# A selective-scan kernel on one core: another order of work in the first group of units

## The edit

In the first group alone: the first two z products (of four; the others stay in the second group) are made and copied ahead of the second half of group 1's convolution, which moves to slot 2; GpSimd multiplies units 2, 3, 8 and 9 by C instead of 0, 1, 3, 8, 9, 12 and 13, and VectorE takes the other six pairs; the exponentials of units 8 to 11 come one slot earlier and the Softplus follows those of the token units in slot 8; the Silu of group 2 goes from slot 13 to 14; its convolution goes from slots 10 and 11 to 8 and 10; TensorE turns tokens ahead of group 1's x_dbl, in slot 6.

```diff
-FIRST_LATER_STAGES = {"copy x_dbl": 6, "u0": 6, "u1": 7, "take u0": 7, "take u1": 8, "softplus": 9, "dtx": 10}
-SECOND_SILU, SECOND_X_DBL = 5, 5
-LATE = 3
+FIRST_LATER_STAGES = {"copy x_dbl": 6, "u0": 6, "take u0": 6, "u1": 7, "take u1": 7, "softplus": 8, "dtx": 9}
+SECOND_CONVOLVE, SECOND_SILU, SECOND_X_DBL = 2, 5, 6
+FIRST_CONVOLVE, FIRST_CONVOLVE_READ = (8, 8, 10, 10), 9
+LATE = {"silu": 4, "x_dbl": 2, "tokens": 2}
-FIRST_EXPS_AFTER = (2, 5, 6, 8, 10, 16, 16, 18, 20, 24, 24, 24, 26, 28, 30, 32)
+FIRST_EXPS_AFTER = (2, 5, 6, 8, 10, 16, 18, 20, 24, 24, 24, 24, 26, 28, 32, 32)
+FIRST_POOL_C = (2, 3, 8, 9)
+def pool_c_units(b, s):
+    return POOL_C[s] if b or s else FIRST_POOL_C
...
 # ScalarE, slot n == COPY_REV (1) of the first group
                             for half in range(2):
                                 copy_w_conv_rev(half)
+                            for j in range(CHUNKS):
+                                copy_z(0, j)
                         for j in range(DT * CHUNKS):
-                            if n == PROJECTIONS_READ[f"z{j}"] + late(b, s) and s == j // 2:
+                            if n == PROJECTIONS_READ[f"z{j}"] and s == j // 2 and group:
                                 copy_z(b, j)
...
 # VectorE, times_c_pair
-                if not (group == 0 and n < CH_RING):
+                if group == 0 and n < CH_RING:
+                    dve.wait_ge(weights_ps, 2)
+                    dve.wait_ge(scaled_rev, 2)
+                else:
                     dve.wait_ge(summed, UNITS * group + n - CH_RING + 2)
...
 # TensorE, project_z
                 if j == 0 and first:
-                    pe.wait_ge(u_taken, 4)
+                    pe.wait_ge(weights_sb, 6)
+                    pe.wait_ge(ht_sb, CHUNKS)
+                    pe.wait_ge(conv_sb, 2)
 # TensorE, convolve of group 1
-                    pe.wait_ge(*((conv_sb, 2) if a else (rep_dtx_sb, 2)))
+                    pe.wait_ge(*((z_raw, CHUNKS) if a else (rep_dtx_sb, 2)))
...
 # TensorE, batch
                             turn_tokens(b, s, n + 1, 1)
+                        if first and s == 0 and n == SECOND_CONVOLVE:
+                            convolve(0, 1, 1, None)
+                        if first and s == 0 and n == SECOND_X_DBL:
+                            make_x_dbl(0, 1)
...
-                        if first and s == 0 and n == SECOND_X_DBL:
-                            make_x_dbl(0, 1)
...
 # TensorE, ahead of the batches
                 transpose_scaled_rev(half)
-            convolve(0, 1, 1, None)
+            for j in range(CHUNKS):
+                project_z(0, j, True)
             batches(pe, batch)
```

More of the change, by code:

```diff
@@ L67 @@
           (0, 1, 4, 5, 8, 9, 12, 14))
-NPC = sum(len(units) for units in POOL_C)
-NVC = NG * UNITS - NPC
+FIRST_POOL_C = (2, 3, 8, 9)
 LN1_EPS, LN2_EPS, QUANT_EPS, QB = 1e-5, 1e-3, 1e-5, 128.0
@@ L151, in last_of_slot, with groups_to, for_vector, joined @@
     return (r // 2) * (UNITS // DT) + 6 + r % 2
+def pool_c_units(b, s):
+    return POOL_C[s] if b or s else FIRST_POOL_C
+def groups_to(b, s):
+    return [divmod(q, NG) for q in range(NG * b + s)]
 def vector_c(b, s, n=0):
-    return NVC * b + sum(UNITS - len(POOL_C[i]) for i in range(s)) + sum(m not in POOL_C[s] for m in range(n))
-def for_vector(s, n):
-    return n not in POOL_C[s] or n ^ 1 not in POOL_C[s]
+    return (sum(UNITS - len(pool_c_units(*q)) for q in groups_to(b, s))
+            + sum(m not in pool_c_units(b, s) for m in range(n)))
+def for_vector(b, s, n):
+    return n not in pool_c_units(b, s) or n ^ 1 not in pool_c_units(b, s)
 def c_banks(b, s, n=0):
[L166 to L173, removed]
+    return (sum(for_vector(*q, m) for q in groups_to(b, s) for m in range(0, UNITS, 2))
+            + sum(for_vector(b, s, m) for m in range(0, n, 2)))
+def joined(b, s, n):
+    return n not in pool_c_units(b, s) and n ^ 1 not in pool_c_units(b, s)
 def pool_c(b, s, n=0):
-    return NPC * b + sum(len(POOL_C[i]) for i in range(s)) + sum(m in POOL_C[s] for m in range(n))
+    return (sum(len(pool_c_units(*q)) for q in groups_to(b, s))
+            + sum(m in pool_c_units(b, s) for m in range(n)))
 def build(nc, h, w_in, w_out, conv_w_f, conv_b_f, wx_f, wdt_f, bdt_f, alog_f, d_f,
@@ L342, in prepares, with late @@
                 for stage, step in FIRST_STAGES.items():
-                    if step + late(b, s) == n:
+                    if step + late(b, s, stage) == n:
                         prepare(*following(*nxt), stage)
-        def late(b, s, by=LATE):
-            return 0 if b or s else by
+        def late(b, s, stage):
+            return 0 if b or s else LATE[stage]
         def batches(eng, body):
@@ L355, in wait_c_product @@
         def wait_c_product(eng, b, s, n):
-            if n in POOL_C[s]:
+            if n in pool_c_units(b, s):
                 eng.wait_ge(ch_pool, pool_c(b, s, n) + 1)
@@ L666, in batch @@
                     for n in range(UNITS):
-                        if n - 1 in POOL_C[s]:
+                        if n - 1 in pool_c_units(b, s):
                             times_c(b, s, n - 1)
@@ L931, in batch @@
                                 norm_out(of, h_e)
-                        if n == CONVOLVE_READ + late(b, s) and not (last and s >= NG - 2):
+                        if n == (CONVOLVE_READ if group else FIRST_CONVOLVE_READ) and not (last and s >= NG - 2):
                             prepare(*following(*following(b, s)), "take conv0")
                         prepares(prepare, b, s, n, last)
-                        if n == FIRST_STAGES["silu"] + late(b, s):
+                        if n == FIRST_STAGES["silu"] + late(b, s, "silu"):
                             if s in (1, 2):
@@ L1230, in batch @@
                         if not (first and s == 0 and n == 0):
-                            if joined(*prev[1:]):
+                            if joined(*prev):
                                 if prev[2] % 2:
                                     times_c_pair(prev[0], prev[1], prev[2] - 1)
-                            elif prev[2] not in POOL_C[prev[1]]:
+                            elif prev[2] not in pool_c_units(*prev[:2]):
                                 times_c(*prev)
@@ L1255, in _ @@
             batches(dve, batch)
-            if joined(NG - 1, UNITS - 1):
+            if joined(BATCH - 1, NG - 1, UNITS - 1):
                 times_c_pair(BATCH - 1, NG - 1, UNITS - 2)
@@ L1602, in batch @@
             def batch(b, first, last):
-                before_conv = ((z_raw, DT * CHUNKS * b + 2), (z_raw, DT * CHUNKS * (b + 1)),
+                before_conv = ((u_taken, 4) if first else (z_raw, DT * CHUNKS * b + 2), (z_raw, DT * CHUNKS * (b + 1)),
                                (ht_sb, CHUNKS * (b + 2)), (resid_ready, 2 * b + 1))
@@ L1609, in batch @@
                     for n in range(UNITS):
-                        if n % 2 and for_vector(s, n):
+                        if n % 2 and for_vector(b, s, n):
                             broadcast_c(b, s, n - 1)
@@ L1620, in batch @@
                         for k in range(TAPS):
-                            if n == CONVOLVE[k] + late(b, s) and not (last and s >= NG - 2):
+                            if n == (CONVOLVE if NG * b + s else FIRST_CONVOLVE)[k] and not (last and s >= NG - 2):
                                 convolve(*following(*following(b, s)), k // 2, before_conv[s], range(k % 2 * 2, k % 2 * 2 + 2))
@@ L1629, in batch @@
                         for j in range(DT * CHUNKS):
-                            if n == PROJECTIONS[f"z{j}"] + late(b, s) and s == j // 2:
+                            if n == PROJECTIONS[f"z{j}"] and s == j // 2 and NG * b + s:
                                 project_z(b, j, first)
@@ L1635, in batch @@
                                     transpose_h(b + 1, c)
-                        if n == FIRST_STAGES["x_dbl"] + late(b, s, 2) and not (last and s >= NG - 2):
+                        if n == FIRST_STAGES["x_dbl"] + late(b, s, "x_dbl") and not (last and s >= NG - 2):
                             make_x_dbl(*following(*following(b, s)), before_x_dbl[s])
@@ L1647, in batch @@
                             add_units(b, s, n - 3)
-                        if first and s == 0 and n == SECOND_X_DBL:
-                            make_x_dbl(0, 1)
                         if last and s == NG - 1 and n == CLOSING["affine"]:
                             start_last_output()
-                        if n == TOKENS_TAKEN[0] + late(b, s, 2) and not (last and s == NG - 1):
+                        if n == TOKENS_TAKEN[0] + late(b, s, "tokens") and not (last and s == NG - 1):
                             take_tokens(*following(b, s), 0)
@@ L1716, in _ @@
             last_output_half(1)
-            pe.wait_ge(ch_vector, NVC * BATCH)
+            pe.wait_ge(ch_vector, vector_c(BATCH, 0))
             pe.wait_ge(scanned, 2 * UNITS * NG * BATCH)
```

## The program it belongs to

```
xz = h @ W_in.T;  x, z = xz[..., :256], xz[..., 256:]      # h: [4, 1024, 128]
x  = silu(causal_conv4(x) + conv_b)
x_dbl = x @ Wx.T;  dt, B, C = split(x_dbl, 64 | 16 | 16)
dt = softplus(dt @ Wdt.T + bdt)
state_t = exp(dt_t * A) * state_{t-1} + (dt_t * x_t) * B_t  # per channel and state
y  = sum_n(state * C) + D * x
out = (y * silu(z)) @ W_out.T        # forward, and again on the reversed sequence
x1 = layernorm(h + out + out_rev)
result = layernorm(x1 + bitlinear_ffn(x1))    # ternary weight, one global maximum
```

## Where the time went without the edit

| | us |
|---|---|
| median of 3 runs | 870.91 |
| lowest, highest | 865.49, 872.37 |
| the profiled execution | 865.05 |
| its span in the trace | 863.3 |

### One profiled run, no edit

One profiled execution on the slowest core, in us unless ns is written; L12 is line 12 of the kernel. 1 busy time (PEld: TensorE's weight loads), 2 busy tenths in 40 slices (PEclk: granted clock), 3 DMA queues, 4 the chain that ended last, 5 costly groups with the idle time before them and its releaser, 6 DMA issues. The chain is left out here.

```text
span 863.3 us, 9816 instructions
## 1 busy us (share of the span) xinstructions
PE 640.2 (74%) x2651; PEld 262.1 (30%) x2651; DVE 800.6 (93%) x822; ACT 655.3 (76%) x1151; POOL 796.6 (92%) x404
## 2 busy tenths in 40 slices
PE   8778686958778796868778696878779586658484
PEld 4432231413233231313323241323324132123234
DVE  6785999999999999999999999999999999999976
ACT  4767887977869886977888786977888786975614
POOL 0787999999999999999999999999999999999926
PEclk9999997989899897989899897989889998867887
DMA  3855846564765765573775566485584556476103
GB/s 74 190 122 105 171 98 148 110 139 92 173 131 123 152 119 112 105 177 78 155 165 110 133 119 131 89 176 108 125 171 91 133 104 143 99 160 192 38 1 98
DMA packets 81799, 107.07 MB, mean 124 GB/s; under 512 B 43600, under 2 KB 56912, under 8 KB 81488
## 3 DMA queue, kind: packets, MB, share of 16 engines
q1 hardware_dynamic: 80144, 105.91, 57.7%
q10 hardware_dynamic: 1600, 0.53, 0.2%
HBM read 33.80 MB, written 6.55 MB: 47 GB/s over the span
## 5 line engine op out<-in xcount | busy, mean ns | idle before, releaser
L609 POOL TENSOR_TENSOR ring<-step_rep,bc_rep 128x1024 f32<-128x1024 f32 x190 | 448.0, 2379 | 7.5 <-DMA step_rep<-step 6.0
L894 ACT ACTIVATE da_ps<-step_rep,neg_a 128x512 f32<-128x512 f32 x382 | 255.6, 690 | 89.2 <-DVE ring L1216 86.3
L632 POOL TENSOR_TENSOR ch<-ring,bc_rep 128x1024 f32<-128x1024 f32 x120 | 284.7, 2375 | 11.1 <-DVE ring L1216 6.3
L1216 DVE TENSOR_TENSOR_SCAN ring<-da_ps,ring 128x512 f32<-128x512 f32 x192 | 220.5, 1201 | 18.2 <-ACT da_ps L894 15.0
L1520 PE MATMUL y_ps<-ch,stack 128*32 128x512 f32 x1024 | 160.4, 702 | 101.1 <-POOL ch L632 68.1
L1216 DVE TENSOR_TENSOR_SCAN ring<-da_ps,carry,ring 128x512 f32<-128x512 f32 x192 | 232.1, 1260 | 2.7 <-ACT da_ps L894 2.7
L811 ACT ACTIVATE dbx_tok<-c_ps,b_cols 128x256 f32<-128x256 f32 x256 | 111.0, 488 | 34.4 <-PE c_ps L1572 32.6
L1511 PE MATMUL c_ps<-x_dbl,select 128*128 128x512 f32 x160 | 103.5, 734 | 32.3 <-DVE ch L1132 25.3
L1132 DVE TENSOR_TENSOR ch<-ring,c_ps 128x2048 f32<-128x2048 f32 x56 | 126.5, 2259 | 0.0
L1440 PE MATMUL pre<-h_t,w_conv 128*128 128x512 f32 x240 | 110.0, 601 | 2.4 <-ACT xs L757 2.4
L1584 PE MATMUL da_ps<-ident,dbx_tok 128*128 128x128 f32 x512 | 76.6, 285 | 28.1 <-DVE ring L1216 26.8
(11 more groups left out here) (221 smaller groups left out, 628.1 us busy)
## 6 DMA issues: line engine op xcount, KB each, us to landing
step_rep<-step SPq DMA_DIRECT2D x252, 256.0 KB, 5.4
bc_rep<-bc_rows SPq DMA_DIRECT2D x96, 256.0 KB, 5.0
h_res<-in_L_attn_hidden_states SPq DMA_DIRECT2D x4, 512.0 KB, 6.4
x_rows<-xn SPq DMA_DIRECT2D x7, 256.0 KB, 5.9
h_in<-in_L_attn_hidden_states SPq DMA_DIRECT2D x3, 512.0 KB, 7.4
xn_rows<-xhat SPq DMA_DIRECT2D x6, 256.0 KB, 2.0
bc_rep<-x_rows SPq DMA_DIRECT2D x1, 1536.0 KB, 9.4
step_rep<-xn_rows SPq DMA_DIRECT2D x1, 1536.0 KB, 6.6
```

The lines of the kernel that those rows point to most:

```text
L609: nc.gpsimd.tensor_tensor(ring[:, i % RING], dtx_rep[:, r], b_rep[:, s % 2, k, :].unsqueeze(1).to_broadcast([P, 2, CHUNK]), ALU.mult).then ...
L632: nc.gpsimd.tensor_tensor(ch[:, n % CH_RING], ring[:, unit(b, s, n) % RING], c_rep[:, s % 2, k, :].unsqueeze(1).to_broadcast([P, 2, CHUNK] ...
L894: nc.scalar.activation(bank, source, ACT.Exp, scale=neg_a[:, half_of(unit), 2 * (unit % 2) + e, g, k:k + 1]).then_inc(da_ready, 1)
L1216: nc.vector.tensor_tensor_scan(in_scan_order(slot, s), in_scan_order(factor, s), in_scan_order(term, s), initial, ALU.mult, ALU.add).then_ ...
```

## Measured

Change in run time: -0.69%.

| | before | after |
|---|---|---|
| median of 20 runs, us | 871.22 | 864.88 |
| lowest, highest | 865.15, 874.0 | 861.45, 867.58 |
| the profiled execution | 865.05 | 865.0 |
| its span | 863.3 | 863.1 |

The ratio is 0.9931, 95% interval 0.9913 to 0.995, and the medians are 6.3 us apart. The two profiled executions are equally long all the same: that of before was as short as its shortest timed run, that of after was an ordinary one. So the two traces are compared stretch by stretch, never by their spans.

What follows compares the result with a forecast made beforehand. GpSimd and VectorE, almost never idle from about 92 us, were taken as the bound. GpSimd could be 5 + 4.7 = 9.7 us ahead, VectorE 6 to 9; 8 us was taken, so 863 us, range 856 to 870.

Steps and rivals of the forecast that it cites:

- the two terms of GpSimd's lead, 5 and 4.7 us: First group: second group's inputs ready some 5 us earlier; two C products behind GpSimd's wait removed, 4.7 us.
- VectorE counts, with its waits less its extra work: First group: VectorE's shortened waits against its added work, followed unit by unit, gain 6 to 9 us at second group's start.
- 3.4 us more work: First group: VectorE gets three more units, in pairs of 2.26 us, costing 3.4 us at most.
- the wait for the turned tokens: First group: VectorE's 3.67 us wait no longer stands behind a C product of GpSimd.
- GpSimd as the tighter engine, 9.7 us ahead: From about 92 us GpSimd is less idle than VectorE; it could be 5 + 4.7 = 9.7 us ahead.
- plus the work it takes from the tighter one: Gain counted beyond reaching the saturated part earlier: work removed from GpSimd, three of seven C products of 2.35 us.
- the Softplus 5 us earlier: ScalarE, first group: Softplus, at 66.97 before, starts some 5 us earlier; so do dt*x and the second group's replication.
- The wait of VectorE behind the Softplus: First group: VectorE's 2.77 us wait behind the Softplus, counted among the waits set against its extra work.
- the wait of 3.64 us behind the third Silu as a gain: First group: VectorE's 3.64 us wait behind the third Silu, counted among the waits set against its extra work.
- the z products cost about 1 us at the start: Start of first group: two z products and copies cost ScalarE's next exponentials about 1 us.

## Afterwards

### Why the prediction was right, and which step of it failed

Forecast were 863 us and a gain of 8 us; measured were 864.88 and 6.3 (ratio 0.9931, 0.9913 to 0.995). The size came out nearly right, but of the parts that were priced for it only one carries most of it, while the two terms of GpSimd's lead, 5 and 4.7 us, brought nothing that the runs can tell; that the sum came so near is in part luck.

**The main cause.** VectorE multiplies units 0 and 1 by C as one pair, and GpSimd, which did both before, does unit 2 instead. In the kernel before, TensorE could not sum units 0 and 1 until GpSimd had finished the second, and being in order it held up everything behind that sum, the turned tokens of unit 6 among it; VectorE waited 3.67 to 4.46 us for them. The kernel before with the third Silu moved took 870.50 us, no faster than before; with units 0 and 1 given to VectorE as well (and unit 2 to GpSimd) it took 865.69. There TensorE starts its first sums at 38.60 us instead of 46.32, where it had waited 6.24 us for GpSimd, unit 6 is scanned with no wait, and the first group gets 4.9 us shorter. The same swap is worth 3.3 us in the order of the changed kernel: with units 12 and 13 on GpSimd in both, it took 869.02 us without the swap and 865.76 with it.

Three things stay open. Units 0 and 1 without the Silu were not tried in the order of before, nor apart from unit 2. Of the 4.9 us, 2.9 come with a later wait (4.65 us against 1.79) that goes with TensorE's clock: two executions of the kernel before, not changed at all, had 4.65 us at a granted clock of 0.67 and 1.79 at 1.00, and whether the swap keeps the clock up there isn't shown. And in the changed kernel itself the first sums start no earlier (46.41 us, before 45.65): TensorE doesn't wait for GpSimd there, since the moved half of the convolution fills the time. Without the swap VectorE waited 4.25 us in that order for a broadcast behind this convolution, but the first groups of the two traces differ by only 1.2 us (61.9 and 60.7). So what was changed to win the time is shown by the medians in both orders, and how it wins it by traces in the order of before alone.

**Right: VectorE counts, with its waits less its extra work.** The prediction followed VectorE and expected 3.4 us more work and the wait for the turned tokens shorter. Its work in the first group rose by 3.0 us, its idle time fell from 18.5 to 12.7. Of the wait of 3.67 us for the turned tokens, 2.85 are left in the changed kernel, behind the moved convolution instead of a product of GpSimd.

**Wrong: GpSimd as the tighter engine, 9.7 us ahead.** This is the step that failed, "plus the work it takes from the tighter one", with the Softplus below: both were to add up to the 9.7 us. In the later groups GpSimd is indeed the less idle of the two (395.36 us busy of 400, VectorE 387.33), but here the higher share didn't make it the bound. With units 12 and 13 given back to it, 4.7 us of work behind its wait, the kernel took 865.76 us, within the noise of 864.88. Of its relief in the first group, 5.4 us, half turned into idle time (13.9 to 16.6 us).

**Wrong: the Softplus 5 us earlier.** It started 2.3 us earlier. With its exponentials one slot earlier, ScalarE stands at a scan of VectorE before it gets to copy x_dbl, 55.38 us instead of 53.22. With Softplus and exponentials back in their old slots that copy came at 52.29 us and the Softplus at 63.24, no later than in the changed kernel, GpSimd waited 5.96 us for the replicated step again, and the kernel took 864.29. So the new slots brought nothing that the measurement shows. The wait of VectorE behind the Softplus can't have been worth much either: the kernel before with units 0 and 1 on VectorE and the Silu moved had all 2.77 us of it and took 865.69.

**Wrong in size: the wait of 3.64 us behind the third Silu as a gain.** Moved alone, the Silu only shifts the wait to the second group's first scan (3.50 us) and the time stays at 870.50. The gap can be filled rather than removed: with the pair of units 12 and 13 on VectorE it shrinks to 1.31 us, but that pair is 2.26 us of new work, so the two together come out even. With that pair on VectorE the Silu's move seems to be worth 1.9 us: with the Silu put back, the changed kernel took 866.81, though the intervals overlap.

**Near: the z products cost about 1 us at the start.** VectorE's wait there grew from 0.87 to 1.78 us. The Softplus that they were to free didn't count, and with the z products put back the time was 864.16. Put back alone, neither Softplus nor z products cost anything, and the swap of units 0, 1 and 2 with the Silu's move reaches 865.69 without either, which the measurement doesn't tell from the whole gain.

The Trainium skill says as much of the choice of engine, on the page "GPSIMD Engine Reference" (4.1 Engine selection): elementwise products belong on VectorE, about twice as fast with two inputs. The traces agree: 2.36 us for one unit on GpSimd, 2.26 us for two on VectorE.

### What to carry to other kernels

When a start-up stretch is bound by a chain through several in-order engines, look for the first instruction at which one engine holds up another's whole list, here a sum on TensorE behind two products of a slow engine, and give that product to the engine that will wait anyway. Price a wait only after asking what comes next on the waiting engine: a wait that is moved, or filled with new work, is not a gain. And undo parts one by one, and look at more than one trace: of four parts here one carries most of the gain.

### What the runs showed of the hardware

Executions of one kernel spread by 12 us (864.45 to 876.78). Two of its traces differ by 10.0 us in span: 1.3 before the first scan, 2.7 in the first group and 5.9 in the later ones. In the longer one TensorE's granted clock was 0.66 over 40 to 50 us, where it had waited 6.07 us for GpSimd, and 0.67 over 60 to 70; in the shorter one 0.84 and 1.00, and the wait for turned tokens beside the second stretch was 1.79 us instead of 4.65. In the later groups, too, a wait of VectorE grew where products stood at half clock (1.2 GHz): ahead of the residual at 449 us it was 2.18 us in the changed kernel's trace, behind sums of 1.93 us, and 0.59 in the first trace of the kernel before, behind sums of 1.06. The second trace of the kernel before had 2.16 there, so this isn't the change's. The Trainium skill, page "TensorE: Matmul & The Clock Gate" (HAM oscillation), tells of the same chain, waits of TensorE after which its next products run at the low clock; the traces agree with that much. That one execution has such a stretch and another of the same kernel has not is read from the two traces. A single pair of traces, 863.3 and 863.1 us here, thus hid a gain of 6.3 us.
